# Routed rows gathered by an inverse permutation, and rows transposed on TensorE, in a Mamba and mixture-of-experts kernel

## What was changed

The scatter and its padded slots go. VectorE builds one-hot matrices of slot tile and slot line while shared blocks 5 to 10 run, TensorE multiplies them (64 matmuls of 395 columns), and the product gives for each slot its token and weight. GpSimd then gathers the rows of each routed block from `rows_dram` with one indirect DMA a tile. All rows, shared ones too, come untransposed into `xg`; TensorE transposes each tile in 8 steps into PSUM, and ScalarE copies it to `xT`. A shared pair of blocks uses the same `xT`, so it is transposed once.

```diff
-RW = 2 * H + 4
+RW = 2 * H
+KTN = TOPK * NT
+NV = 5
...
-    slots_dram = nc.dram_tensor("slots_dram", (MAXT * P, RW // 2), U32, kind="Internal").ap()
...
+        xg = sb("xg", [P, 2, BT, RW], F16)
+        inverse_mem = ExitStack()
+        count_up = inverse_mem.enter_context(nc.sbuf_tensor("count_up", [P, P], BF16))
+        in_line = inverse_mem.enter_context(nc.sbuf_tensor("in_line", [P, P, KTN], BF16))
+        in_tile = inverse_mem.enter_context(nc.sbuf_tensor("in_tile", [P, NV, MAXT, KTN], BF16))
+        inverse_mem.close()
 
...
-            sp.wait_ge(pad_ok, 3)
-            for s in range(2):
-                tiles = slots_dram.rearrange("(n p) c -> p n c", p=P)[:, s::2, :]
-                sp.dma_start(tiles, pad_row[:, s, :].bitcast(U32).unsqueeze(1).to_broadcast(
-                    [P, tiles.shape[1], RW // 2])).then_inc(pad_stored, 16)
-            sp.dma_start(out[T:, :].rearrange("(s p) c -> p s c", p=P),
-                         pad_row[:, :, 0:2 * H].bitcast(F32)).then_inc(pad_stored, 16)
...
-            def load_xT(b, src):
-                wait(sp, up_done, b.n * NC - NC)
-                sp.sem_inc(x_turns, 1)
-                sp.dma_start_transpose(xT[:, b.s, :, 0:b.w], src.bitcast(F16)[:, 0:2 * H]).then_inc(xT_in[b.s], 16)
+            def load_xg(b):
+                wait(sp, tr_done, b.q - BT)
+                sp.dma_start(xg[:, b.x, :, :].bitcast(U32),
+                             rows_dram[b.q * P:b.q * P + TB, :].rearrange("(t p) c -> p t c", p=P)).then_inc(xg_row[b.x], 16)
...
             sp.wait_ge(row_stored[0], 16 * LC)
-            load_xT(blk(0), rows_dram[0:TB, :])
+            load_xg(blk(0))
+            load_xg(blk(2))
...
-            sp.dma_start(xr[:].bitcast(U32), rows_dram.rearrange("(t p) c -> p t c", p=P)).then_inc(xr_in, 16)
-            with sp.Fori(2, NSB // 2) as i:
-                shared(i, (blk_s(i, 0), blk_s(i, 1)))
...
+            for n in range(4, NSB, 2):
+                load_xg(blk(n))
...
-                load_xT(b, slots_dram[bass.ds(row, b.w), :])
-            sp.wait_ge(scattered, 16 * TOPK * NT)
-            sp.dma_start(meta[:, BT * NSB:, :],
-                         slots_dram[:, H:].rearrange("(t p) c -> p t c", p=P)).then_inc(meta_in, 16)
...
-            def scatter(k, tiles):
-                for t in tiles:
-                    pool.indirect_dma_start(out=slots_dram[:, :],
-                                            out_offset=bass.IndirectOffsetOnAxis(ap=slot[:, k, t:t + 1], axis=0),
-                                            in_=xr[:, t, :].bitcast(U32), in_offset=None).then_inc(scattered, 16)
...
+            def gather(b):
+                if isinstance(b.n, int) and b.n == NSB:
+                    pool.wait_ge(slots_ready, 1)
+                pool.wait_ge(tr_done, b.q - b.bt_prev)
+                pool.tensor_copy(source[:, b.s, 0:b.bt], tok_of[:, bass.ds(b.m - BT * NSB, b.bt)]).then_inc(source_ok, 1)
+                pool.wait_ge(source_ok, b.n - (NSB - 1))
+                pool.sem_inc(gather_turns, 1)
+                for t in range(b.bt):
+                    pool.indirect_dma_start(out=xg[:, b.s, t, :].bitcast(U32), out_offset=None,
+                                            in_=rows_dram[:, :],
+                                            in_offset=bass.IndirectOffsetOnAxis(ap=source[:, b.s, t:t + 1], axis=0)
+                                            ).then_inc(xg_in[b.s], 16)
 
...
-            for h in range(2 * TOPK):
-                k = h // 2
-                if h % 2 == 0:
-                    if k:
-                        pool.wait_ge(scattered, 16 * NT * k)
-                    pool.tensor_copy(xr[:, :, RW - 4:RW - 2].bitcast(F32), w_top[:, :, k:k + 1]).then_inc(xr_weight, 1)
-                    pool.wait_ge(xr_weight, k + 1)
-                scatter(k, range(NT // 2 * (h % 2), NT // 2 * (h % 2 + 1)))
-                add(blk(SLOTS_AT + h))
-            with pool.Fori(TOPK + SLOTS_AT // 2, NA // 2) as i:
...
+            def turn(cur, nxt, after):
+                if after is not None and after.routed:
+                    gather(after)
+                if not isinstance(cur.n, int) or cur.n:
+                    add(prev_of(cur))
...
+            def take_xT(b):
+                wait(act, up_done, b.n * NC - NC if b.routed else (b.n - 2) * NC)
+                for t in range(b.bt):
+                    act.wait_ge(tr_done, b.q + (t + 1))
+                    act.activation(xT[:, b.x, :, t * P:(t + 1) * P], tp[t][:], ACT.Copy).then_inc(xT_ready, 1)
...
-                pe.wait_ge(xT_in[b.s], half_count(b.n, b.s, 16))
+                pe.wait_ge(xT_ready, b.q + b.bt)
...
+            def turn_xg(b):
+                pe.wait_ge((xg_in if b.routed else xg_row)[b.x], b.g * 16)
+                wait(pe, xT_ready, b.q)
+                for t in range(b.bt):
+                    for k in range(2 * KT):
+                        mm = pe.transpose(tp[t][:, k, :], xg[:, b.x, t, k * P:(k + 1) * P], ident16[:])
+                    mm.then_inc(tr_done, 1)
             def turn(cur, nxt, after):
+                if after is not None and after.turned:
+                    turn_xg(after)
                 if nxt:
                     up(nxt)
                 down(cur)
 
...
+                if cur is not None and isinstance(cur.n, int) and cur.n == INVERT_AT:
+                    pe.wait_ge(split_ready, 1)
+                    pe.wait_ge(rank_read, 1)
+                    values = in_tile[:].rearrange("p v a k -> p (v a) k")
+                    for k in range(KTN):
+                        mm = pe.matmul(pr[:, 0:NV * MAXT], in_line[:, :, k], values[:, :, k], start=(k == 0),
+                                       stop=(k == KTN - 1))
+                    mm.then_inc(inv_done, 1)
...
+            def route_tiles():
+                link(dve.tensor_tensor(in_tile[:, 0], rows3(count_up[:, 0:MAXT], KTN), cols3(tile_of[:], MAXT),
+                                       ALU.is_equal))
+            def route_lines(half):
+                lines = slice(half * (P // 2), (half + 1) * (P // 2))
+                dve.tensor_tensor(in_line[:, lines], rows3(count_up[:, lines], KTN), cols3(line_of[:], P // 2),
+                                  ALU.is_equal)
+            def route_token():
+                dve.tensor_tensor(in_tile[:, 1], in_tile[:, 0], cols3(t_kt[:], MAXT), ALU.mult)
+            def route_weight(v):
+                dve.tensor_tensor(in_tile[:, 2 + v], in_tile[:, 0], cols3(w_part[:, v], MAXT), ALU.mult)
+            def route_row():
+                dve.tensor_scalar(in_tile[:, 0], in_tile[:, 0], p_one[:], None, ALU.mult).then_inc(split_ready, 1)
...
+            def route_6():
+                dve.wait_ge(inv_done, 1)
+                link(dve.tensor_copy(inv[:].rearrange("p v a -> p (v a)"), pr[:, 0:NV * MAXT]))
+                dve.tensor_tensor(inv[:, 2], inv[:, 2], inv[:, 3], ALU.add)
+                dve.scalar_tensor_tensor(out=inv_t[:], in0=inv[:, 1], scalar=float(P), in1=inv[:, 0],
+                                         op0=ALU.mult, op1=ALU.add)
+                link(dve.tensor_scalar(inv_u[:], inv[:, 0], 0.5, None, ALU.is_lt))
+                dve.tensor_tensor(meta[:, BT * NSB:, 0].bitcast(F32), inv[:, 2], inv[:, 4], ALU.add)
+                dve.tensor_tensor(inv_u[:], inv_u[:], spare_row[:], ALU.mult)
+                link(dve.tensor_scalar(inv_t[:], inv_t[:], -1.0, 0.0, ALU.add, ALU.max))
+                dve.tensor_tensor(meta[:, BT * NSB:, 1], inv_t[:], inv_u[:], ALU.add)
+                dve.tensor_copy(tok_of[:], inv_t[:]).then_inc(slots_ready, 1)
+                dve.wait_ge(slots_ready, 1)
+            routing = {0: (route_0,), 1: (route_1,), 2: (route_2,), 3: (route_3,), 4: (route_4, route_5),
+                       5: (route_tiles,), 6: (lambda: route_lines(0),), 7: (lambda: route_lines(1),),
+                       8: (route_token, lambda: route_weight(0)),
+                       9: (lambda: route_weight(1), lambda: route_weight(2)), 10: (route_row,),
+                       INVERT_AT + 1: (route_6,)}
 
```

More of the change, by code:

```diff
@@ L48 @@
 TILES = 2 * NA + 3 * NSMALL
-RW = 2 * H + 4
+RW = 2 * H
+KTN = TOPK * NT
+NV = 5
 assert NS == 2 and NA % 2 == 0 and NSB % 2 == 0
-SLOTS_AT = 4
 RANK_AT = 2
-PEELED = SLOTS_AT + 2
+INVERT_AT = 10
 WS = 64.0
@@ L70, in __init__ @@
         self.w = bt * P
+        self.routed = not isinstance(n, int) or n >= NSB
+        self.turned = self.routed or n % 2 == 0
+        self.x = s if self.routed else n // 2 % 2
+        self.q = t - BT * (NSB // 2) if self.routed else BT * (n // 2)
+        self.g = g if self.routed else n // 4 + 1
 def blk(n):
@@ L145, in build @@
         Cb = sb("Cb", [P, DS, L])
+        inp_w = sb("inp_w", [P, DM // P, H])
+        Ddiag = sb("Ddiag", [P, ET, P])
         Cf = Cb[:].rearrange("p n l -> p (n l)")
@@ L186, in build @@
         dest = sb("dest", [P, 2, BT], U32)
+        source = sb("source", [P, 2, BT], U32)
+        ident16 = sb("ident16", [P, P], F16)
```

(146 more changed lines are left out.)

33 lines of the change are left out of this document (11 added, 22 removed).

## The computation

```python
xt = layernorm(x)                                   # 2048 rows of 512
scores = softmax(xt @ gate_w.T)                     # 16 experts in 4 groups, best 2 groups kept
w, eidx = top_k(masked, 4); w = w / w.sum(-1)       # 4 experts for each row
# expert e: down[e] @ (silu(g) * u), with g, u = split(up[e] @ row), inner width 352
out = x + sum_k w[k] * expert[eidx[k]](row) + shared(row)   # shared: inner width 704
```

## Where the time went without the edit

| | |
|---|---|
| time, median of 3 runs | 1394.07 us (1379.03 to 1394.57) |
| time of the profiled execution, its span | 1370.16 us, 1368.0 us |
| mean granted TensorE clock | 0.923 of full |
| TensorE matmul busy | 1112.8 us (81%) |
| VectorE busy | 1040.0 us (76%) |
| ScalarE busy | 654.7 us (48%) |
| GpSimd busy | 609.0 us (45%) |
| DMA, read and written in HBM | 153.01 MB, 75.92 MB |
| share of the chain that ended last: DMA, VectorE, issue, TensorE | 35%, 22%, 17%, 12% |

### Its profile

How to read it: one execution, slowest core, us unless ns; L and a number is a source line. 1 busy time by engine, 2 the same in 40 slices (tenths; PEclk the granted TensorE clock), 3 DMA queues, 4 the chain that set the end, 5 groups by cost and what they waited for, 6 DMA issues and landing times.

```text
span 1368.0 us, 21443 instructions
## 1 busy us (share of the span) xinstructions
PE 1112.8 (81%) x6539; PEld 671.8 (49%) x6539; DVE 1040.0 (76%) x1748; ACT 654.7 (48%) x1118; POOL 609.0 (45%) x367
## 2 busy tenths in 40 slices
PE   5767777776677667759999875999998998989884
PEld 1222122322232223238776554777775776767673
DVE  3789999999989999967732224777776887788683
ACT  5744744465455635333121113555555765666562
POOL 1656664567546775620266662223322232232232
PEclk8789988999898999978999998999999999999997
DMA  3799330215011500047899989999999999999994
GB/s 106 274 315 294 144 132 18 77 61 193 23 39 56 215 31 32 0 133 205 145 184 185 203 177 223 262 270 272 268 278 275 335 291 314 299 290 289 310 292 54
DMA packets 191214, 258.61 MB, mean 189 GB/s; under 512 B 133232, under 2 KB 133360, under 8 KB 180160
## 3 DMA queue, kind: packets, MB, share of 16 engines
q1 hardware_dynamic: 169776, 210.54, 52.3%
q0 software_dynamic: 21104, 45.95, 18.5%
q10 hardware_dynamic: 288, 1.57, 0.3%
HBM read 153.01 MB, written 75.92 MB: 167 GB/s over the span
## 4 chain that ended last, share of the span: by engine, by line
DMA 35%; DVE 22%; issue 17%; PE 12%; POOL 6%; ACT 5%; DVEq 1%; POOLq 0%; SPq 0%; ACTq 0%
DMA out<-yb,dest 33%; DVE dA L1156 12%; PE yp L968 5%; DVE hc L1165 4%; POOL slots_dram L621 3%; PE pu L1030 3%; DVE u L1109 3%; POOL out L634 3%; DVE stat L1091 1%; PE py L1043 1%; DMA slots_dram<-xr,slot 1%; PE pp L909 1%; PE pp L898 1%; ACT dA L759 1%; ACT sz L699 1%
## 5 line engine op out<-in xcount | busy, mean ns | idle before, releaser
L1030 PE MATMUL pu<-xT,up_hl 128*128 128x256 f16 (+3 forms) x4608 | 461.1, 263 | 40.0 <-DVE up_hl L1227 27.3
L1030 PEld LDWEIGHTS pu<-xT,up_hl 128*128 128x128 f16 (+1 forms) x4608 | 420.6, 108 | 90.7 <-issue 37.2
L968 PE MATMUL yp<-hc,ident 128*128 128x512 f32 x512 | 313.4, 714 | 155.7 <-DVE hc L1165 155.4
L634 POOL DMA_INDIRECT out<-yb,dest x111 | 192.7, 1736 | 454.8 <-DMA out<-yb,dest 351.3
L575 POOL TENSOR_TENSOR dBu<-du,Bb 128x1024 f32<-128x1024 f32 x128 | 300.8, 2352 | 191.3 <-DVE dA L1156 191.1
L1156 DVE TENSOR_TENSOR_SCAN dA<-dA,dBu 128x512 f32<-128x512 f32 x256 | 310.3, 1218 | 41.5 <-ACT dA L759 41.4
L968 PEld LDWEIGHTS yp<-hc,ident 128*128 128x128 f32 x512 | 88.6, 210 | 362.9 <-DVE hc L1165 346.0
L1043 PE MATMUL py<-dn_hl,a_hl 128*128 128x512 f16 (+1 forms) x999 | 230.8, 384 | 15.2 <-DVE yb L1258 15.2
L759 ACT ACTIVATE dA<-delta,negA 128x512 f32<-128x512 f32 x256 | 171.0, 686 | 142.4 <-DVE hc L1165 142.1
L1227 DVE SCALAR_TENSOR_TENSOR up_hl<-up_raw,up_hl 128x704 f16<-128x704 f32 x200 | 176.9, 886 | 52.6 <-ACT up_hl L819 50.4
L819 ACT ACTIVATE up_hl<-up_raw 128x704 f16<-128x704 f32 x200 | 155.8, 780 | 105.0 <-DMA up_raw<-in_upT 101.0
(11 more groups left out here) (144 smaller groups left out, 621.5 us busy)
## 6 DMA issues: line engine op xcount, KB each, us to landing
up_raw<-in_upT SPq DMA_DIRECT2D x50, 1408.0 KB, 7.1
dn_raw<-in_downA SPq DMA_DIRECT2D x50, 512.0 KB, 8.3
Bb<-bc_dram SPq DMA_DIRECT2D x16, 1024.0 KB, 4.7
Cb<-bc_dram SPq DMA_DIRECT2D x16, 1024.0 KB, 4.8
slots_dram<-pad_row SPq DMA_DIRECT2D x1, 10280.0 KB, 40.5
slots_dram<-pad_row SPq DMA_DIRECT2D x1, 10023.0 KB, 74.7
dn_raw<-in_downB SPq DMA_DIRECT2D x50, 192.0 KB, 8.9
rows_dram<-row SPq DMA_DIRECT2D x16, 257.0 KB, 3.3
```

The source lines that it names most:

```text
L634: pool.indirect_dma_start(out=out[:, :], out_offset=bass.IndirectOffsetOnAxis(ap=dest[:, b.s, t:t + 1], axis=0), in_=yb[:, b.s, t, :], in_ ...
L968: pe.matmul(yp[n % 2][:], ident[:], hc[:, r, :], start=False, stop=False, skip_group_check=True).then_inc(sum_done, 1)
L1030: mm = pe.matmul(pu[c][0:m, half * TB:half * TB + b.w], up_hl[:, b.s, w, k, half * I + at:half * I + at + m], xT[:, b.s, v * KT + k, 0:b.w ...
```

## Expected

TensorE was taken to bound the expert blocks; 58 us added against 35 to 40 us removed gave about +20 us, with a small gather stall unsized on top. The forecast was 1408 us, from 1370 to 1455 us.

## On the chip

New time over old: 1.032, so slower.

| | before | after |
|---|---|---|
| time, median (lowest to highest) | 1386.55 us (1376.73 to 1394.57) | 1430.57 us (1428.88 to 1431.57) |
| profiled execution, its span | 1370.16 us, 1368.0 us | 1430.46 us, 1428.7 us |
| TensorE matmul busy | 1112.8 us | 1200.1 us |
| DMA packets; of these under 512 B | 191214; 133232 | 56568; 7728 |
| HBM written | 75.92 MB | 38.27 MB |

The kernel became slower: 1.032 times the time of before, 95% interval 1.0232 to 1.0407. The before runs scatter by 18 us, the after runs by 3 us; the profiled execution of before, 1370.16 us, was quicker than each of its four timed runs, so that the two spans lie 60.7 us apart and the medians 44 us.

A forecast was written before the change was run, and what follows sets the result against it.

The forecast's parts named there:

- the class given 0.36: Whole kernel: slower by over 2%, chance 0.36; within 2% had 0.46 and faster by over 2% had 0.18.
- The sum of +20 us: Whole kernel: 58 us added on TensorE against 35 to 40 us removed, without any stall from the gather.
- TensorE bounds the expert blocks, so its added work counts in full: Expert blocks, 618 to 1352 us: TensorE busy 677 of 734 us, so only 57 us are idle.
- The scatter's removal gives some 30 us: First two stretches: without 64 scatters between GpSimd's adds, TensorE regains some 30 of 37 idle us.
- A tile's 8 transposes cost 0.47 us, 44 us in all: Expert blocks: 8 added TensorE transposes a tile at 58 ns each, over 95 tiles, 44 us.
- The 3 us for the first block's transposes and copies: Ahead of the first block's matmuls: its transposes and copies add about 3 us.
- The inversion costs 11 us: 64 matmuls at 171 ns: One-hot matmuls on TensorE: 395 columns each, priced from 111 ns for 256 columns, 11 us added.
- The gather stalls TensorE a little: Paired stage: gather issued behind an add, landing 7.3 us after issue, rows wanted about 10 us later; small stall, size doubtful.
- Without transposing DMAs, TensorE wins perhaps 5 to 10 us: DMA engines: transposes leave them, but only TensorE's idle time can be won, perhaps 5 to 10 us.
- VectorE's one-hot products fit in its slack: Shared blocks: VectorE is busy 92 us in 207, so its new products fit mostly into the slack.
- the forecast's strongest way to the other side: Whole kernel: nearly all 57 idle us go, plus the timed runs' excess over the profiled run; about 1362 us.

## Afterwards

### Why the prediction was right in direction and range, and where its terms were mis-sized

The kernel was forecast at 1408 us (1370 to 1455), with no change beyond 2% as the likeliest class; it measured 1430.57 us, 1.032 times before, in the class given 0.36. The main cause of the loss is twofold, and each part was shown by undoing it alone. The matrix product that inverts the permutation reads its moving operand in steps of 128 bytes and takes 44.9 us instead of 11; with adjacent columns the kernel takes 1397.35 us. The gather of routed rows stands behind an output add in GpSimd's queue, so that TensorE waits for it in most pairs; issued one turn earlier it gives 1384.71 us. With both the kernel takes 1352.07 us, 0.983 times the kernel before timed beside it (1375.17 us): the idea of the change gains, and its form cost 78.5 us.

That the time fell in the range is in part luck. The inversion cost 34 us more than forecast and the gather 48 us that the sum did not have; against that, what the change gave back was about 68 us instead of 35 to 40, and the transposes cost 9 us less. The sum of +20 us gives 1390 us on the profiled execution of before and 1414 us on the timed 1394.07 us; from which of them 1408 us was taken is not said.

- **TensorE bounds the expert blocks, so its added work counts in full.** Right. In the kernel after, the shared and large routed stages have under 1 us of idle TensorE time, and the whole of the inversion shows in the span.
- **The scatter's removal gives some 30 us.** Right, a little low in the profiled stages. With the scatter left out of the kernel before, the sixteen shared blocks take 187.4 us instead of 223.9 us, and the kernel 25 to 30 us less.
- **A tile's 8 transposes cost 0.47 us, 44 us in all.** Right, a little high. 16 of them take 0.90 us between the matmuls around them, 56 ns each, and a large block takes 12.65 us instead of 11.75 us. On their price the Trainium skill, page "TensorE: Matmul & The Clock Gate", section "Part 4: PE-mode transpose", gives about 275 ns for one 128x128 transpose in one kernel's context; by that the 760 transposes are an estimated 209 us. The trace does not agree for a stream of them: the records last 219 ns each, but they overlap, and the pace is 56 ns. In the pairs even less is added, 19.06 us a pair with the gather early against 18.2 us in undisturbed pairs of before, where TensorE had a gap of 0.47 us that is now filled. All in all 7 + 13 + 15 = 35 us. The 3 us for the first block's transposes and copies came true: its up matmuls start 6.4 us after the last group of router matmuls starts, instead of 3.3 us.
- **The inversion costs 11 us: 64 matmuls at 171 ns.** This is one of the two steps that failed. It took the pace of 256 adjacent columns and scaled it to 395; the operand's layout, plain in the diff as the last index `k` of a tile with 64 of them in 2-byte numbers, was not taken into account. The trace has 0.70 us a matmul, 1.78 ns a column, four times the pace of adjacent columns. With the columns adjacent the term is 11.1 us, as forecast. The Trainium skill, page "Advanced Engine Details and Errata", section "SBUF Cachelines", says that SBUF is read in lines of 16 bytes and that taking a different line for each element has a penalty; the trace agrees, at a factor of four for the operand that streams through; only this one step, 128 bytes, was measured. The slow pace does not come from the clock: the first 4.5 us of the inversion ran at full clock with the same pace. Nor from the stationary operand: with that alone adjacent 42.5 us remain.
- **The gather stalls TensorE a little.** Right that it stalls, far too small; this is the other step that failed. The prediction saw that the gather is issued behind an add and lands about 7 us later, with about 10 us to spare, and put nothing for it in the sum. The add, the copy of the indices and the gather's issue take 4.4 us, the landing 5.5 us: 9.9 us from the add's issue, and the add itself waits for VectorE's finished product (136.3 us over 28 waits in the paired stage), and seldom, other than the forecast had it, for the add before it (16.8 us over 4). The rows come up to 2.7 us late, 19 times in 17 pairs, and after seven of these waits the matmuls run slower: the paired stage takes 375.1 us instead of 327.0 us, 48 us in all. 33 us of that is idle time and 16 us more busy time for the same matmuls; some 12 us of the 16 stand in the turns right behind those seven waits, where the granted clock was as low as 0.75 over 6.8 us.
- **Without transposing DMAs, TensorE wins perhaps 5 to 10 us.** Too low. The pairs took 341.4 us before, and 343.5 us without the scatter. With the transposing DMAs gone, the transposes on TensorE and the gather out of the way, they take 327 us, although the transposes add 15 us. So about 29 us came back. That it is the transposing DMAs is argued, not isolated: in the kernel before, the queue that issues the weight loads also issues them and is held 4.8 us (median) by each of the routed ones, packets under 512 bytes fell from 133232 to 7728, and the late weights (32.8 us of waits) and the wait for adds to land (24.5 us) are gone. Which of these sets TensorE's idle time stays open.
- **VectorE's one-hot products fit in its slack.** Right: 2.8 to 5.4 us each, with TensorE busy 145.88 of 145.90 us up to the inversion.

The sum, by stages of the profiled executions: shared -36.5 (scatter) + 44.9 (inversion) + 7.2 (transposes) and 2 more = +17.6 us, of which 1.3 us is a clock still low right behind the inversion (the same blocks take 50.7 us there and 49.4 us with adjacent columns); large routed +12.6 (transposes) - 2.5 (scatter's after-effects; 164.5 against 167.0 us) = +10.1 us; pairs +15 (transposes) - 29 (given back) + 48 (late gather) = +34 us. That is 61.7 us between the profiled executions; the medians differ by 44 us, as the timed runs of before took a median of 16 us longer than its profiled one, and those of after did not. This excess going was part of the forecast's strongest way to the other side, with nearly all of the 57 us idle time given back. By its own terms, 58 us added and 57 us taken from the profiled 1370.16 us, that way gives 1371 us and not the 1362 us stated. With the operand's columns adjacent and the gather a turn earlier, TensorE's idle time in these stages was 3 us and the kernel took 1352.07 us.

### What to carry to other kernels

Read the layout of a matmul's operands before pricing it by its columns: the index that varies along the moving operand's columns belongs innermost in memory, even if the engine that writes it then runs at half rate, when that engine has slack. Where a transfer feeds the bounding engine, count the instructions that stand before it in its issuing queue, and issue it as early as its buffer is free; here that needed no new buffer, only another order, and was worth 46 us. A summary that says an engine waits 2 us at a time understates the cost if the clock drops after some of the waits.

### What the runs showed of the hardware that had not been expected

- A moving operand of 2-byte numbers in steps of 128 bytes streams at 1.78 ns a column, against 0.44 ns adjacent (174 ns for 395 columns), and its pace was the same at a granted clock of 1.00 and of 0.50. The same step in the stationary operand lengthens a weight load of 128 columns from 98 ns (the shortest with adjacent columns) to 165 to 188 ns.
- The granted clock fell from 1.00 to 0.50, that is from 2.4 to 1.2 GHz, while the records show the matmul engine busy without a gap (4.50 of 4.50, 4.00 of 4.00 and 7.00 of 7.00 us in the three stretches): full records were no sign of a full clock here. With adjacent columns it stayed at 1.00.
- Waits of TensorE of 2.05 to 2.71 us were followed by slower matmuls in seven cases, at a lower granted clock where it was read (0.75 over the 6.8 us behind one of 2.22 us); in five of the seven the 72 matmuls of 128 columns behind the wait took 5.02 to 5.81 us instead of 4.18 us, in the other two those of 256 columns took 9.30 and 9.69 us instead of 8.02 us. Behind a wait of 2.45 us the 72 of 128 columns took 4.18 us.
- VectorE's operation on two 2-byte operands took 2.78 us for 5056 elements with both innermost indices in steps of one element, and 5.41 or 5.42 us when one operand repeats the same element along the innermost index.
